# GpSimd's waits for TensorE replaced by timed pauses in a graph network

## The edit

Ahead of each group's gathers, GpSimd no longer waits for `tpw_ready` or `layers_done`; it writes zeros to 1000 columns of a scratch tile and waits for that memset. In an attention block the four waits for `found_ready` give way to three memsets of 700 columns, ahead of gathers 4, 8 and 13. The waits for free buffers and for indices stay.

```diff
-PACE, LAG = 4, 2
+PAUSE, PAUSE1 = 1000, 700
+QUIET_BEFORE = (4, 8, 13)
...
+        paused = sb("paused", [P, PAUSE])
...
+        quiet, quiet1 = sem("quiet"), sem("quiet1")
...
+            def pause(columns, signal, count):
+                pool.memset(paused[:, 0:columns], 0.0).then_inc(signal, 1)
+                pool.wait_ge(signal, count)
+
...
             def gather_again(it, k, m, loads, all_tiles=False):
+                pause(PAUSE, quiet, (it - 1) * SLOTS + k + 1)
                 pool.wait_ge(tpw_used, it * SLOTS + k - 1)
-                if k % HALF == 0:
-                    pool.wait_ge(tpw_ready, it * SLOTS + k - 1)
-                else:
-                    pool.wait_ge(layers_done, it * SLOTS + k)
                 if k == 0:
                     pool.wait_ge(idx_in[m], loads * 16 + 16)
                 pool.nop(nofuse=True)
...
                 for t in range(GT1):
-                    if t % PACE == 0 and t < GT1 - 1:
-                        pool.wait_ge(found_ready, b * PT + PT + t // PACE * 2 - LAG)
+                    if t in QUIET_BEFORE:
+                        pause(PAUSE1, quiet1, b * len(QUIET_BEFORE) + QUIET_BEFORE.index(t) + 1)
                         pool.nop(nofuse=True)
                     gather(ring[:, k, t, :], table[:, :], idx1[:, k, t:t + 1]).then_inc(ring_in[k], 16)
```

## The program it belongs to

```python
# layer 0, for every edge
w = silu(silu(edge_radial @ W1 + b1) @ W2 + b2) @ W3 + b3   # 256 weights per edge
m = products of h[src], edge_sh and w                      # 32 values per edge
agg = segment_sum(m, dst) / 4
x = layernorm(x + h_self + agg)
# layer 1, for every edge
e = leaky_relu(s_src[src] + s_dst[dst])
ex = exp(e - segment_max(e, dst)[dst])
alpha = ex / segment_sum(ex, dst)[dst]
x = layernorm(x + segment_sum(h[src] * alpha, dst))
```

## Baseline

| | us |
|---|---|
| median of three runs | 7906.93 (7906.14 to 7907.43) |
| span of the profiled execution | 8423.6 |
| TensorE busy | 6705.5 (80%) |
| VectorE busy | 6512.7 (77%) |
| ScalarE busy | 2820.1 (33%) |
| GpSimd busy | 5375.5 (64%) |
| 600 to 4500 (messages): TensorE, VectorE, GpSimd busy | 3003, 3145, 2402 of 3900 |
| 5200 to 8200 (attention): TensorE, VectorE, GpSimd busy | 2869, 2411, 2055 of 3000 |

### One profiled run, no edit

The page is one execution under the profiler, slowest core; times in us unless marked ns, Lnnn a source line. Parts: engine busy times, 40 slices in busy tenths (PEclk is TensorE's granted clock), DMA queues, the critical chain, the costliest instruction groups (busy, mean ns, idle before and its releaser), DMA issues.

```text
span 8423.6 us, 93644 instructions
## 1 busy us (share of the span) xinstructions
PE 6705.5 (80%) x26126; PEld 5191.3 (62%) x26126; DVE 6512.7 (77%) x11130; ACT 2820.1 (33%) x4982; POOL 5375.5 (64%) x5400
## 2 busy tenths in 40 slices
PE   6777777777777777777777508999999999999992
PEld 4555555555555555555555407888888888888881
DVE  7888877888878787888787537878787788787874
ACT  4555555555545545544444201111111111111110
POOL 5666666666656666666565566666666666666666
PEclk8888888888888888888888659999999999999996
DMA  2222122222222211211111202222222222222221
GB/s 62 42 41 42 40 41 42 42 42 41 41 39 42 41 41 38 42 39 35 34 33 32 48 18 47 50 51 48 48 53 48 48 48 53 48 48 53 48 48 27
DMA packets 318658, 363.23 MB, mean 43 GB/s; under 512 B 157447, under 2 KB 259511, under 8 KB 317963
## 3 DMA queue, kind: packets, MB, share of 16 engines
q0 software_dynamic: 175840, 136.07, 12.2%
q1 hardware_dynamic: 142794, 226.94, 8.4%
HBM read 251.38 MB, written 111.20 MB: 43 GB/s over the span
## 4 chain that ended last, share of the span: by engine, by line
PE 59%; issue 16%; another core or an unknown queue 9%; DVE 8%; ACT 6%; POOL 1%; DMA 1%; ACTq 0%; DVEq 0%; SPq 0%; POOLq 0%
PE tpw L662 26%; PE tpw L595 12%; PE hid L662 8%; PE hid L604 4%; PE hid L585 4%; PE hid L581 4%; ACT early L685 2%; ACT nearx L707 1%; POOL msgs L475 1%; ACT hid L679 1%; DVE early L974 1%; DVE prod L962 1%; DVE msgs L1023 1%; DVE prod L953 1%
## 5 line engine op out<-in xcount | busy, mean ns | idle before, releaser
L475 POOL DMA_INDIRECT early<-in_x_wide,idx x2870 | 2803.5, 977 | 1793.9 <-issue 1724.5
L475 POOL DMA_INDIRECT prod<-table,idx x2125 | 2180.5, 1026 | 1023.1 <-issue 597.1
L662 PE MATMUL tpw<-highs,hot 128*128 128x462 f32 x5250 | 1993.8, 380 | 78.1 <-issue 62.1
L662 PE MATMUL tpw<-lows,hot 128*128 128x462 f32 x5250 | 1979.3, 377 | 50.9 <-issue 50.3
L595 PE MATMUL tpw<-w3s,early 128*128 128x256 f32 x6252 | 1842.4, 455 | 6.9 <-issue 6.9
L595 PEld LDWEIGHTS tpw<-w3s,early 128*128 128x128 f32 x6252 | 1384.4, 229 | 575.5 <-issue 341.9
L662 PEld LDWEIGHTS tpw<-highs,hot 128*128 128x128 f32 x5250 | 1007.2, 192 | 234.7 <-issue 107.0
L662 PEld LDWEIGHTS tpw<-lows,hot 128*128 128x128 f32 x5250 | 1002.1, 191 | 186.1 <-issue 75.4
L685 ACT ACTIVATE early<-hid,b2s 64x384 f32<-64x384 f32 x1042 | 601.5, 577 | 1008.9 <-PE hid L585 570.1
L581 PE MATMUL hid<-early,w1s 16*128 16x384 f32 x1044 | 546.3, 607 | 485.3 <-ACT early L685 410.0
L585 PE MATMUL hid<-hid,w2s 128*128 128x384 f32 x1042 | 499.2, 563 | 500.2 <-ACT hid L679 274.0
(11 more groups left out here) (186 smaller groups left out, 8729.0 us busy)
## 6 DMA issues: line engine op xcount, KB each, us to landing
big<-qrows SPq DMA_DIRECT2D x126, 512.0 KB
scan<-prod SPq DMA_DIRECT2D x125, 425.0 KB
scan<-sums SPq DMA_DIRECT2D x130, 384.0 KB
early<-in_x_wide,idx POOLq DMA_INDIRECT x2870
prod<-table,idx POOLq DMA_INDIRECT x2125
qbx<-qx SPq DMA_DIRECT2D x131, 128.0 KB
early<-in_radial_t SPq DMA_DIRECT2D x262, 48.0 KB
sh<-in_sh SPq DMA_DIRECT2D x131, 48.0 KB
```

What stands on the lines that cost most here:

```text
L475: return pool.indirect_dma_start(out=dest, out_offset=None, in_=source, in_offset=bass.IndirectOffsetOnAxis(ap=index, axis=0))
L662: mm = pe.matmul(found[i][:, 0:BC], hot(c)[:, g, at:at + P], split(s, g), start=g == 0 and s == 0, stop=g == NBATCH - 1 and s == SPLITS - 1)
```

## Measured

Change in run time: +5.0%.

The changed kernel takes 8299.29 us (8296.74 to 8301.81) against 7906.86 before (7906.14 to 7907.43): a ratio of 1.0496, 95% interval 1.0483 to 1.0509, or 392 us slower.

A forecast was written before the change was run, and what follows sets the result against it. It took TensorE to pace the attention blocks and no engine to be full in the message iterations. With a direct sum near zero, 70 us plus 10 us gave 7906.93 - 80, about 7827; predicted 7830 us, 7640 to 7985.

The forecast's parts named there:

- inside the 2.85 us that GpSimd idles: Message iterations: the pause ahead of the gather at 2017.41 runs within GpSimd's 2.85 us of idle time.
- take their place: Attention blocks: three short memsets replace GpSimd's removed waits, about 2.9 us in each of 125 blocks.
- The gain that was forecast: Whole kernel: 80 us, from 70 us of ScalarE's waits and 10 us of TensorE's idle time.
- a tenth of 703.7 us: Message iterations: 70 us won from ScalarE's 135 waits without visible releaser, by shifting gathers away from such stalls.
- 10 us of TensorE's idle time: Attention blocks: 10 us won of TensorE's idle time, at most 131 us between 5200 and 8200.
- the removed waits are worth nothing by themselves: Attention blocks: removing GpSimd's waits of 185.1 and 181.6 us gains nothing, as no engine waits for these rows.
- the wait for a free buffer stays: Message iterations: GpSimd's next gather still waits for VectorE's buffer, coming 0.18 us after it is freed.
- TensorE sets the pace of the blocks: Attention blocks: TensorE is the pacing engine, busy 2869 of the 3000 us between 5200 and 8200.
- The way to the other side that was named: Pauses or earlier gathers lengthen stalls by that tenth, or memsets hold up VectorE: near 7980 us; slower 0.28.
- the stalls that the prediction names: Message iterations: VectorE waits 582.5 us for ScalarE's spread rows; ScalarE loses 703.7 us before its first activation.

The follow-up runs named there:

- the undisturbed trace: The kernel before, profiled once more with no edit: 7907.86 us measured, trace span 7906.1 us.

## Afterwards

### Why the prediction was wrong

**The main cause.** The pauses make GpSimd the slowest engine. Without them, and without the old waits, the kernel took 7905.1 us, the same as before (7907.4); with them 8299.3. A message iteration took 34.18 us without pauses, and GpSimd had 4.9 us of it to spare. Its four pauses take 6.0 us, which makes 34.2 - 4.9 + 6.0 = 35.3; 35.26 was measured. (From 600 to 4400 GpSimd's gathers and pauses are 49% of the chain that ended last, and time without a visible releaser is 26%; the rest passes through transfers and VectorE.) In an attention block TensorE needs 23.6 us, and GpSimd had about 0.9 us to spare. Its three pauses of 1.15 us take 3.45, and its 17 gathers together are 0.4 us shorter than without pauses (1.011 us on average instead of 1.036): 23.6 - 0.9 + 3.45 - 0.4 = 25.75, and 25.8 was measured. The gathered rows then come late: VectorE waits for them for 492.0 us, a wait that the kernel before doesn't have, and TensorE for VectorE's one-hots. Layer 0 ended 140 us later than without pauses (4617.0 against 4476.6), and the stretch from its end to the end of the blocks was 253 us longer (3524.9 against 3272.1), together the 393 us between the two traces. With pauses of half the columns layer 0 ended only 4 us later than without pauses, as they fit into the slack there, while the blocks, where they don't fit, took 174 us more.

**The step that failed: the pauses were counted as free.** The prediction put the pause of the messages "inside the 2.85 us that GpSimd idles" ahead of one group of gathers. In the blocks it let three short memsets "take their place", the place of 2.9 us of waits. So its sum has no term for the pauses, and they measured 6.0 us in an iteration and 3.45 us in a block, against 4.9 and 0.9 us to spare. In a second trace of the kernel before, as long as its timed runs, GpSimd's waits for TensorE from 5200 to 7700 are 122.9 us in 106 blocks, 1.2 us each instead of 2.9.

What was missing is a sum over GpSimd's own work. In a block 17 gathers at 1.25 us from start to start are 21.3 us of 23.6, so three pauses had room only if each cost less than 0.8 us. In an iteration 22 gathers and a row of destinations are 28.8 us of 34.2, and 6.0 us don't fit. The trace that the prediction read would have hidden this: in it a block took 25.4 us (11020 matmuls in 2500 us, 112 a block) and an iteration about 35.9, and there the same sums would have fitted. A wait that is removed can't pay for a pause that is added: a wait ends at a time set by TensorE and shrinks when GpSimd comes late, while a pause has a fixed length, whatever the others do. Nor does a pause end with its memset: 0.75 to 0.94 us pass until the next gather, instead of 0.30.

**The gain that was forecast had no ground.** The prediction took a tenth of 703.7 us in which ScalarE waited for nothing visible, and 10 us of TensorE's idle time. Neither is in a trace that is as long as the timed runs. The trace that the prediction read spans 8423.6 us, 6.5% above the timed 7906.9; profiled again, the same kernel spans 7906.1 us, ScalarE's waits have a releaser, and TensorE is never idle from 5200 to 7700. Both times were on record ahead of the prediction, and the gap between them, 517 us, was over six times the gain of 80 us that was forecast. What disturbed that one execution is not known.

**What was right.** That the removed waits are worth nothing by themselves: without waits and pauses the time changed by a factor of 0.9996 (0.9987 to 1.0006). That the wait for a free buffer stays, and that TensorE sets the pace of the blocks before the change. The way to the other side that was named, memsets holding up VectorE or lengthened stalls, was not the one that came. VectorE's second product took 1.347 us on average from 600 to 4400 with pauses and 1.343 without, and its reductions in the blocks 0.624 us in both; it is GpSimd itself that is late. Of the stalls that the prediction names, VectorE's wait for ScalarE went from 650.5 us in the undisturbed trace to 588.1, and ScalarE's for TensorE's first layer from 427.9 to 464.2.

**Busy shares hid it.** From 5200 to 7700 the changed kernel shows TensorE busy for 2370 us, VectorE for 1999 and GpSimd for 1867, and yet the chain holds only GpSimd. The 0.30 us between two gathers and the 0.75 behind a memset count as idle, yet no gather in the rows read came sooner. The Trainium skill, "Perfetto Trace Analysis", section "Identifying the Most-Contended Engine", judges VectorE, ScalarE and GpSimd by occupancy and takes the engine of highest occupancy for the one to optimize first. Here the trace differs: GpSimd, at 75% of the stretch, holds back VectorE at 80%, and the measurement decides.

**What stays open.** With the pauses in the messages alone the kernel took 153 us more than before, with those in the blocks alone 258, in sum 19 us more than with both. In the first of the two layer 0 ended at 4633.2 us, 16 later than with both, from the same code for the messages; no run shows why. With the old waits put back beside the pauses the kernel took 8417.2 us, 118 more than with the pauses alone, and only a part of that is accounted for by GpSimd's waits for TensorE.

### What to carry to other kernels

Before a delay is put on an engine that is off the critical path, add up that engine's own period, from the start of an instruction to the start of the same one a round later, with the gaps between its instructions, and compare it with the period of the stage: only the difference is free, and it is counted stage by stage. What a small instruction costs is the shift of the next one's start, not its own duration. A wait adapts to the engine waited for and here cost nothing while there was slack; a pause of fixed length doesn't adapt, and here the two together cost more than either. And compare the span of a trace with the timed median first: a trace that is 6% too long can show stalls, and slack, that the timed kernel doesn't have.

### What the runs showed of the hardware

In most rows a gather of GpSimd takes 0.94 to 0.95 us. Two that ran beside VectorE's seven one-hots took 1.25 and 1.19 us (6001.41 to 6004.44 in the kernel after), and two beside the next seven 0.99 and 1.28 (6008.41 to 6011.27). In the blocks the mean was 1.036 us without pauses and 1.011 with them. The Trainium skill, "SBUF — State Buffer", section "SBUF: two separate sides", says that GpSimd can't write a DMA's descriptors while VectorE runs an operation in a two-port performance mode, as it is locked out of the port pair that they share. The three long gathers are compatible with that, but no run here shows that the one-hots are such operations, and none takes them away.

The time from the end of a memset to the next gather hardly depends on its size: 0.75 us behind 350 and behind 700 columns in the blocks, 0.80 to 0.94 behind 500 and behind 1000 in the messages, where nothing else held the gather. The memsets themselves took 0.41, 0.70, 0.53 and 0.96 us. So, as an estimate from the 0.75 us and the usual 0.30, even a very short memset that is waited for would cost about 0.45 us; no run here tried one.
